# Capsule routing: two row gathers at a time, the table's tail behind the rows, no masked gram products

### Which function is being tuned?

```python
u = (emb_table[seq] @ s_w + s_b).reshape(b, 200, 4, 128).transpose(0, 2, 1, 3)
capsule_b = zeros((b, 4, 200))
for _ in range(3):
    capsule_b = where(seq == 0, -10000.0, capsule_b)   # masked items share evenly
    c = softmax(capsule_b, axis=1)
    v = squash(einsum('bks,bksd->bkd', c, u))
    capsule_b = capsule_b + einsum('bksd,bkd->bks', u, v)
w = softmax(einsum('bd,bkd->bk', emb_table[seq[:, -1]], v))
score = einsum('bk,bkd->bd', w, v) @ emb_table.T       # 512 x 12500
```

### What does the change do?

At most two row gathers are in flight: each waits for the last but one before it. The first four table pieces are sent as before, and the other 16 wait for all rows. ScalarE sends the constants and the parameters only when seq has landed. The `masked_gram` products are gone: a masked item's share enters the sums as a product with the table's row 0, and the even shares enter `bias_gram`'s product through the coefficients. In the last step the capsule products have half the columns. The projection's columns lie in the order of their use, and the bias is added to the first of three parts, where it had a fourth. The list of stages is new.

```diff
-PIECES_A_BLOCK = 2
+ROWS_UNDER_WAY = 2
...
+        def tiles_to(g, j):
+
+            return g * TILES + BLOCK_START[j] + BLOCK_TILES[j]
+
+        def wait_rows(engine, tiles):
+
+            for turn, landed in enumerate(rows_landed):
+                engine.wait_ge(landed, 16 * ((tiles - turn + ROWS_UNDER_WAY) // (ROWS_UNDER_WAY + 1)))
...
             for i in range(TABLE_PIECES):
-                if i >= EARLY_PIECES:
-                    b = (i - EARLY_PIECES) // PIECES_A_BLOCK
-                    sp.wait_ge(rows_landed[b], 16 * BLOCK_TILES[b % BLOCKS])
+                if i == EARLY_PIECES:
+                    wait_rows(sp, GROUPS * TILES)
                 sp.dma_start(tableT_sb[:, i * PIECE:(i + 1) * PIECE], tableT[:, i * PIECE:(i + 1) * PIECE]
                              ).then_inc(table_landed, 16)
...
-            for g in range(GROUPS):
-                for j in range(BLOCKS):
-                    for t in range(BLOCK_START[j], BLOCK_START[j] + BLOCK_TILES[j]):
-                        nc.gpsimd.indirect_dma_start(
-                            out=exact[:, g * TILES + t, 0, :], out_offset=None, in_=table,
-                            in_offset=bass.IndirectOffsetOnAxis(ap=index[:, g, t:t + 1], axis=0)
-                        ).then_inc(rows_landed[g * BLOCKS + j], 16)
+            for n in range(GROUPS * TILES):
+                g, t = divmod(n, TILES)
+                if n >= ROWS_UNDER_WAY:
+
+                    before = n - ROWS_UNDER_WAY
+                    pool.wait_ge(rows_landed[before % (ROWS_UNDER_WAY + 1)], 16 * (before // (ROWS_UNDER_WAY + 1) + 1))
+                nc.gpsimd.indirect_dma_start(
+                    out=exact[:, n, 0, :], out_offset=None, in_=table,
+                    in_offset=bass.IndirectOffsetOnAxis(ap=index[:, g, t:t + 1], axis=0)
+                ).then_inc(rows_landed[n % (ROWS_UNDER_WAY + 1)], 16)
...
+            act.add_instruction(mybir.InstLoadActFuncSet(name=nc.get_next_instruction_name(), act_func_set_id=EXP_LN_SET))
+            act.wait_ge(seq_landed, 16 * LIST_PARTS)
             act.dma_start(consts[:, :], consts_in).then_inc(consts_landed, 16)
             act.dma_start(params[:, :], params_in).then_inc(weights_landed, 16)
-            act.add_instruction(mybir.InstLoadActFuncSet(name=nc.get_next_instruction_name(), act_func_set_id=EXP_LN_SET))
...
+                elif stage == "shares":
+
+                    act.wait_ge(coef_parts_ready[g], i + 1)
+                    for h, row in ((0, P // 2), (1, 0)):
+                        here = masked_coef[row:row + 1, g * GROUP_USERS:(g + 1) * GROUP_USERS].rearrange("o (t h) -> o t h", h=HALVES)
+                        nc.scalar.copy(coef[g][row:row + 1, :].rearrange("o (t h k) -> o t h k", h=HALVES, k=K)[:, :, h, :],
+                                       here[:, :, h].unsqueeze(2).to_broadcast([1, TILES, K])).then_inc(shares_ready[g], 1)
...
                 if stage == "split_rest":
                     b, here = g * BLOCKS + i, tiles_of(g, i)
-                    dve.wait_ge(rows_landed[b], 16 * BLOCK_TILES[i])
+                    wait_rows(dve, tiles_to(g, i))
...
-            def masked_share(g):
-                for k in range(K):
-                    mm(both_ps[g][capsule(k), :], masked_coef[0:1, g * GROUP_USERS:(g + 1) * GROUP_USERS], masked_gram[0:1, k, :], True, False)
+            def both(i):
+                return 2 * D if i < STEPS - 1 else D
+
+            def masked_users(g):
+                return masked_coef[0:1, g * GROUP_USERS:(g + 1) * GROUP_USERS]
...
-            pe.wait_ge(grams_copied, 4)
-            for i in range(2):
-                mm(logits_ps[i][0:1, :], row0, w_gram[:, 2 * i:2 * i + 2, :].rearrange("d k e -> d (k e)"), True, False)
-                mm(logits_ps[i][0:1, :], ident[0:1, 0:1], bias_gram[0:1, 2 * i:2 * i + 2, :].rearrange("d k e -> d (k e)"), False, True
-                   ).then_inc(masked_gram_ready, 1)
...
                     for k in range(K):
-                        last = mm(both_ps[g][capsule(k), :], sums[g][:, 0:GROUP_USERS] if i == 0 else sums[g][:, capsule(k)],
-                                  w_gram[:, k, :], False, True)
+                        last = mm(both_ps[g][capsule(k), 0:both(i)], sums[g][:, 0:GROUP_USERS] if i == 0 else sums[g][:, capsule(k)],
+                                  w_gram[:, k, 0:both(i)], False, True)
...
-                    users = projT[g][:, :, :].rearrange("d i (k t h) -> d t i h k", k=K, h=HALVES)
+                    users = projT[g][:, :, :].rearrange("d i (t h k) -> d t i h k", k=K, h=HALVES)
                     for t in range(TILES):
                         for j in range(X_PARTS):
-                            last = mm(lg[:, t, 0:X_PARTS, :, :], partsT[:, g * TILES + t, j, :], users[:, t],
-                                      j == 0, j == X_PARTS - 1)
+                            last = mm(lg[:, t, :, :, :], partsT[:, g * TILES + t, j, :], users[:, t],
+                                      False, j == X_PARTS - 1)
...
+                elif stage == "masked_sum":
+
+                    mm(sums_ps[g][:, 0:COLS].rearrange("d (m k) -> d m k", k=K), row0[0:1, :],
+                       masked_users(g).unsqueeze(2).to_broadcast([1, GROUP_USERS, K]), True, False)
```

More of the change, by code:

```diff
@@ L46 @@
 C_PARTS = 2
-LOGIT_PARTS = X_PARTS + 1
 COEF_SCALE = 256
@@ L71 @@
 EARLY_PIECES = 4
-PIECES_A_BLOCK = 2
-PARAMS = {"w": K * D, "wT": K * D, "bias_all": K * D, "bias_rows": D, "bias_col": K, "row0": 1}
+ROWS_UNDER_WAY = 2
+PARAMS = {"w": K * D, "wT": K * D, "bias_all": K * D, "bias_rows": D, "bias_col": K, "row0": D}
 def constant_columns(users):
@@ L102 @@
 ORDER_TEXT = """
[L103 to L126, removed]
@@ L127 @@
-match_sum:1.2 score:0.3 attend:1.2 attention:1.2 least:1.2 score_copy:0.3 gain:1.2 final:1.2 final_copy:1.2
-score:1.4 score_copy:1.4 score:1.0 score_copy:1.0 score:1.2 score_copy:1.2 score:1.1 score:1.3 score_copy:1.1
-score_copy:1.3 score:1.5 score_copy:1.5 score:1.6 score_copy:1.6
+split_rest:0.0 split_low:0.0 turn:0.0 turn_copy_even:0.0 masked_first:0.0 turn_copy_odd:0.0 first:0.0 newest:0.0
+masked_first:1.0 newest_copy:0.0 split_rest:0.1 share_bias:0.0 split_low:0.1 share_bias:1.0 turn:0.1
@@ new lines @@
+turn_copy_even:0.1 first:0.1 turn_copy_odd:0.1 split_rest:0.2 split_low:0.2 first:0.2 turn:0.2 split_rest:0.3
+turn_copy_even:0.2 split_low:0.3 turn_copy_odd:0.2 first:0.3 turn:0.3 turn_copy_even:0.3 split_rest:0.4 first:0.4
+sum:0.0 split_low:0.4 capsules:0.0 turn:0.4 high:0.0 mid:0.0 low:0.0 spread_bias:0.0 square:0.0 turn_copy_odd:0.4
+turn_back:0.0 one_plus:0.0 log:0.0 length:0.0 back_copy:0.0 denominator:0.0 inverse:0.0 project:0.0 split_rest:1.0
+split_low:1.0 masked_sum:0.0 add_parts:0.0 first:1.0 turn:1.0 factor:0.0 turn_copy_even:1.0 spread_factor:0.0
@@ new lines @@
+turn_copy_odd:1.0 scale:0.0 peak:0.0 shift:0.0 exp:0.0 split_rest:1.1 split_low:1.1 total:0.0 turn:1.1 invert:0.0
+coefs:0.0 turn_copy_even:1.1 first:1.1 turn_copy_odd:1.1 coef_low:0.0 routes:0.0 shares:0.0 share_bias:0.1
+split_rest:1.2 split_low:1.2 sum:0.1 turn:1.2 turn_copy_even:1.2 split_rest:1.3 first:1.2 split_low:1.3 capsules:0.1
+turn_copy_odd:1.2 turn:1.3 high:0.1 mid:0.1 first:1.3 turn_copy_even:1.3 first:1.4 split_rest:1.4 spread_bias:0.1
+sum:1.0 split_low:1.4 square:0.1 capsules:1.0 one_plus:0.1 log:0.1 low:0.1 length:0.1 turn:1.4 denominator:0.1
@@ new lines @@
+high:1.0 mid:1.0 turn_back:0.1 low:1.0 square:1.0 turn_copy_odd:1.4 turn_back:1.0 spread_bias:1.0 log:1.0 one_plus:1.0
+inverse:0.1 back_copy:1.0 factor:0.1 length:1.0 project:1.0 back_copy:0.1 denominator:1.0 inverse:1.0 factor:1.0
+spread_factor:1.0 add_parts:1.0 project:0.1 scale:1.0 peak:1.0 spread_factor:0.1 shift:1.0 add_parts:0.1 exp:1.0
+masked_sum:1.0 masked_sum:0.1 total:1.0 invert:1.0 coefs:1.0 coef_low:1.0 scale:0.1 shares:1.0 routes:1.0
+accumulate:0.1 peak:0.1 shift:0.1 share_bias:1.1 exp:0.1 sum:1.1 total:0.1 capsules:1.1 invert:0.1 coefs:0.1
@@ new lines @@
+coef_low:0.1 high:1.1 routes:0.1 shares:0.1 mid:1.1 low:1.1 square:1.1 turn_back:1.1 log:1.1 one_plus:1.1 sum:0.2
+spread_bias:1.1 back_copy:1.1 length:1.1 project:1.1 denominator:1.1 inverse:1.1 factor:1.1 spread_factor:1.1
+add_parts:1.1 share_bias:0.2 capsules:0.2 scale:1.1 masked_sum:1.1 accumulate:1.1 square:0.2 peak:1.1 match:0.2
+log:0.2 shift:1.1 length:0.2 one_plus:0.2 exp:1.1 denominator:0.2 inverse:0.2 total:1.1 factor:0.2 attend:0.2
+invert:1.1 match_sum:0.2 coefs:1.1 least:0.2 coef_low:1.1 attention:0.2 routes:1.1 shares:1.1 gain:0.2 share_bias:1.2
@@ new lines @@
+sum:1.2 final:0.2 capsules:1.2 final_copy:0.2 score:0.0 square:1.2 one_plus:1.2 log:1.2 match:1.2 score:0.1 length:1.2
+score_copy:0.0 denominator:1.2 inverse:1.2 score:0.2 factor:1.2 score_copy:0.1 attend:1.2 match_sum:1.2 score_copy:0.2
+score:0.3 least:1.2 attention:1.2 score:0.4 score_copy:0.3 gain:1.2 score:0.5 score_copy:0.4 final:1.2 score_copy:0.5
```

(109 more changed lines are left out.)

### Where does the old version spend its time?

One profiled execution on the slowest core, in us unless ns is written; L12 is line 12 of the kernel. 1 busy time (PEld: TensorE's weight loads), 2 busy tenths in 40 slices (PEclk: granted clock), 3 DMA queues, 4 the chain that ended last, 5 costly groups with the idle time before them and its releaser, 6 DMA issues.

```text
span 143.6 us, 2593 instructions; the slowest of 8 cores (118.2 to 143.6 us)
## 1 busy us (share of the span) xinstructions
PE 77.5 (54%) x904; PEld 47.1 (33%) x904; DVE 47.6 (33%) x180; ACT 25.1 (18%) x78; POOL 31.9 (22%) x37
## 2 busy tenths in 40 slices
PE   0051983400000000039967896997997899968920
PEld 0041603300000000035756474963943754323100
DVE  1057314210000000018275845349575454330310
ACT  3041110000000000040330113223032304451210
POOL 0010577777777772000000000000000000000000
PEclk9999998555555555555595558555577558995995
DMA  4857026574968685410000000000000003151560
GB/s 112 224 167 202 21 55 179 116 207 131 250 145 229 147 206 155 123 52 5 0 0 5 0 5 2 0 2 5 0 5 0 5 0 133 61 206 52 200 240 24
DMA packets 6418, 13.17 MB, mean 92 GB/s; under 512 B 1264, under 2 KB 3056, under 8 KB 6400
## 3 DMA queue, kind: packets, MB, share of 16 engines
q1 hardware_dynamic: 5056, 9.65, 21.9%
q0 software_dynamic: 1056, 2.13, 7.2%
q10 hardware_dynamic: 288, 1.17, 3.0%
HBM read 9.75 MB, written 3.20 MB: 90 GB/s over the span
## 4 chain that ended last, share of the span: by engine, by line
PE 43%; another core or an unknown queue 28%; DVE 8%; issue 6%; ACT 5%; DMA 4%; DVEq 0%; SPq 0%; ACTq 0%
PE logits_ps L888 12%; PE capsules_bank L888 10%; PE turned L888 9%; PE sums_bank L888 6%; PE turned L955 5%; DMA seq<-in_seq 4%; ACT outst L574 1%; DVE top L640 1%; DVE keys L642 1%; PE sums_bank L998 1%; ACT squares L544 1%; DVE proj_rest L707 1%; DVE products L711 1%; ACT small L548 1%
## 5 line engine op out<-in xcount | busy, mean ns | idle before, releaser
L464 POOL DMA_INDIRECT exact<-in_table,index x32 | 30.6, 957 | 12.9 <-issue 8.4
L955 PE MATMUL turned<-ident,exact 128*128 128x128 bf16 x96 | 11.8, 308 | 37.6 <-ACT partsT L524 36.6
L955 PEld LDWEIGHTS turned<-ident,exact 128*128 128x128 bf16 x96 | 9.9, 145 | 39.0 <-issue 38.9
L696 DVE COPY partsT<-turned 128x384 f32<-128x384 f32 x8 | 4.5, 556 | 37.7 <-remote 32.5
L888 PE MATMUL turned<-tableT_sb,final 128*32 128x448 f32 (+1 forms) x112 | 15.4, 674 | 0.8 <-ACT final L568 0.5
L888 PE MATMUL logits_ps<-projT,partsT 128*128 128x24 bf16 x192 | 9.0, 219 | 0.6 <-ACT projT L554 0.6
L888 PEld LDWEIGHTS logits_ps<-projT,partsT 128*128 128x128 bf16 x192 | 8.7, 120 | 1.8 <-issue 1.8
L888 PE MATMUL logits_ps<-params 128*128 128x128 f32 x16 | 4.1, 440 | 7.9 <-DMA params<-in_params 7.9
L682 DVE TENSOR_TENSOR exact<-exact 128x512 f32<-128x512 f32 (+1 forms) x10 | 5.7, 575 | 7.5 <-DMA exact<-in_table,index 7.5
L528 ACT COPY newest_rows<-capsules_bank 128x256 f32<-128x256 f32 x1 | 0.4, 372 | 40.8 <-remote 40.8
L574 ACT COPY outst<-turned 128x448 f32<-128x448 f32 (+1 forms) x11 | 5.8, 527 | 8.1 <-PE turned L888 8.1
(11 more groups left out here) (116 smaller groups left out, 88.1 us busy)
## 6 DMA issues: line engine op xcount, KB each, us to landing
tableT_sb<-in_tableT SPq DMA_DIRECT2D x20, 312.5 KB
scores<-outst SPq DMA_DIRECT2D x12, 224.0 KB, 2.1
params<-in_params ACTq DMA_DIRECT2D x1, 834.5 KB, 6.3
exact<-in_table,index POOLq DMA_INDIRECT x32
scores<-outst SPq DMA_DIRECT2D x2, 218.5 KB, 3.6
consts<-in_consts ACTq DMA_DIRECT2D x1, 306.0 KB, 2.9
seq<-in_seq SPq DMA_DIRECT2D x2, 25.0 KB, 4.8
newest<-in_table,newest_index POOLq DMA_INDIRECT x1, 4.8
```

What stands on the lines that cost most here:

```text
L464: nc.gpsimd.indirect_dma_start(out=exact[:, g * TILES + t, 0, :], out_offset=None, in_=table, in_offset=bass.IndirectOffsetOnAxis(ap=index ...
L696: nc.vector.tensor_copy(partsT[:, at:at + PAIR, :, :].rearrange("d t i s -> d (t i s)").bitcast(F32), turned[1][:, 0:PAIR * TURN_WORDS]).t ...
L955: last = nc.tensor.transpose(dst[:, j * P:(j + 1) * P], part(g * TILES + pair * PAIR + j // X_PARTS, j % X_PARTS), ident16[:, :])
```

### How long did it take before?

| what | value |
|---|---|
| time, median of 3 runs | 146.6 us (146.08 to 149.26) |
| profiled execution, span of the slowest core (core 1) | 143.6 us |
| PE, PEld, DVE, ACT, POOL busy on core 1 | 77.5, 47.1, 47.6, 25.1, 31.9 us |
| PE busy on core 1, 30 to 62 us from the start | 0.00 us |
| DMA on core 1, 30 to 40 us from the start | 195 GB/s, engines busy 0.76 |
| first gather on core 1 starts, last gather's issue starts | 15.6 us, 53.7 us |
| products of `masked_gram` on core 1 | 48, 5.3 us |

### Did it help?

New time over old: 0.878, so faster.

The changed kernel takes 127.66 us (median; 126.89 to 128.04) against 146.9 us before it: a ratio of 0.878, with a 95% interval of 0.870 to 0.886. The predicted time was 110 us.

The account below looks back on a forecast made before the run. It took gathers, then TensorE, to bound die 1, and a standstill to bound die 0. Die 1 summed to 63.5 + 40 + 3 = 106 us; leftover stop on die 0 made it 110 us, range 102 to 130.

Parts of the forecast that it names:

- The standstill of die 0 goes away: On die 0, the stop was to go and the die follow die 1; a few microseconds might stay, giving 110 us.
- the unexplained 40.67 us: Wait in core 1's chain before the change, from 21.63 us to 62.3 us, that no engine's work explains.
- the table's tail alone would starve TensorE: Upper-range case on die 0: the stop runs from 61 to 87 us and the end is near 128 us.
- crowded transfers: Assumed reason for the 40.67 us stop: TensorE's supply of instructions or signals waits behind them; the change thins that traffic.
- one gather per 1.45 us, the last row at 61 us: Gathering with two in flight: 1.8 us each at first, 32 gathers in about 49 us, last row near 61 us.
- the work behind the last row, 40 us predicted: Die 1 from group 1's first capsules to the end: 48 us before, 40 us remaining after savings on products and projections.
- 7.5 us of products: Savings behind group 1's first capsules: about 3.5 us masked products, 2 us halved last-step products, some 2 us projections.
- The sum: Die 1's total: 63.5 + 40 + 3 = 106 us.
- Parameters behind seq: At the start, seq alone lands in 2 to 3 us; everything behind starts 4 us earlier, first gather about 11.6 us.
- The scores' wait of 3 us for the table: At the end, the table's last 5.0 MB last to 87 us and can hold the scores 3 us.

### Why the time came out above the prediction

**The main cause of the measured outcome.** Before, the cores of one die stood still for up to 40 us: TensorE's products came through one every 2 us or not at all, and the engines behind it waited for signals. What brought this about, on one die alone, was GpSimd sending its gathers right behind each other, one every 1.21 to 1.25 us. With the gathers and the table sent as before, and the rest of the change kept, one die still ended at 107.3 and the other at 137.3 us (140.15 us for the kernel); with nothing added to that but a pause behind each gather, so that one went out every 2.05 us, the dies ended at 129.1 and 130.8 us (133.76 us). The changed kernel lets GpSimd send at most two gathers ahead, which slows them to one per 1.76 us, and the die that had the standstill went from 142.5 to 125.4 us. With four allowed the standstill came back (107.7 and 138.6 us, 136.34 us for the kernel). The price of the cap is the rest of the outcome: on core 6 the last gather starts at 70.4 us instead of 56.1 us, on six of the eight cores TensorE stands 1.4 to 2.1 us until the last row has landed, and the die that never stood still went from 120.7 to 124.4 us.

**The standstill of die 0 goes away: right, almost.** The prediction had the unexplained 40.67 us go and die 0 follow die 1, with a few microseconds left over; the dies ended at 125.4 and 124.4 us, and on two cores of die 0 waits of 3.8 to 4.6 us without a releaser are left. Its case that the table's tail alone would starve TensorE and end near 128 us did not come; that the kernel took 127.66 us is chance as far as that case goes.

**Its reason was wrong.** The prediction laid the standstill to crowded transfers, behind which TensorE's instructions or signals would wait. With a gather every 2.05 us and the whole table at once the DMA engines were 98% busy for 12 us, four gathers were in flight, and the dies ended at 128.4 and 129.5 us. With four gathers allowed and the table held back, the engines were 21% busy and one die stood still. Nor does a transfer of instructions stand out: the one between 30 and 32 us, as TensorE was about to stop, took 1.1 us on core 4, which stood still, and 1.0 us on core 1, which did not. How gathers in quick succession hold up TensorE, the trace doesn't show.

**The first step that failed: one gather per 1.45 us, the last row at 61 us.** The last row landed at 73.3 us. A gather landed 2.55 us after its issue, near the 2.8 us that the prediction took (the row of the kernel before that it named has 3.9 us beside the table and no figure for a gather alone). But the next one of a pair isn't sent when the row has landed: GpSimd needs another 0.72 us, and a pair takes 3.3 us at best. Without the four early table pieces, the first gather started at 11.9 us and the last one at 65.4 us, 1.73 us for each; the last row landed at 68.4 us, and the kernel took 122.09 us. So the pace is some 7 of the 12 us. The other 4.9 us are the early pieces, behind which the third and the fourth gather stand; the prediction had allowed little for them (one gather per 1.8 us at first). The Trainium skill, DMA: Bandwidth & Descriptors, section Anatomy of one DMA — SWDGE (gpsimd) path, puts most of the time of a small transfer into a fixed part of about 2 us; the 2.4 to 2.6 us that a gather took at least on most cores here are of that size, a little above it.

**The second step that failed: the work behind the last row, 40 us predicted, 49.3 us measured** from group 1's first capsules on, on a core of die 1, where the kernel before had 48.0 us. The prediction took off 7.5 us of products, and TensorE is busy there 0.7 us longer than before, 37.1 us instead of 36.5. Over the whole kernel, on core 6, projections went from 9.0 to 5.8 us, more than the 2 us that were predicted to go; that is not the clock, as they took 5.9 us on core 3 at a granted clock of 0.63 and 5.8 us on core 6 at 0.98. The masked products only went from 5.8 us to 4.1 us of products in the sums, where 3.5 us were predicted to go. The halved products of the last step brought 0.7 us instead of 2 (`w_gram` and `bias_gram` with the coefficients: 9.8 us before, 9.1 us after); in the changed kernel one of half the width takes 0.42 us, one of full width 0.63 us. And these are sums over the whole kernel, of which only a part lies behind group 1's first capsules: before, 24 of the 48 masked products and 96 of the 192 projections. The new list puts 144 of the 192 projections there, because group 0's second step now comes that late, and all 14 score chunks behind the last capsules: 23.3 us from there to the end instead of 20.0 us. The routing in front of the scores became 2.0 us shorter, with TensorE busy 21.1 of its 26.0 us.

**The sum.** For a core without the standstill the prediction added up 63.5 us to group 1's first capsules, 40 us of work and 3 us of waiting for the table, 106 us; core 6 had 75.2, 49.3 and no such wait, 124.5 us.

**The last row sets the end.** Three runs differ in when the rows land and in little else, each read on one core that does not stand still:

| gathers | last row lands | core ends | between |
|---|---|---|---|
| four allowed | 58.4 us | 107.5 us | 49.1 us |
| two, no early table pieces | 68.4 us | 119.4 us | 51.0 us |
| two, as changed | 73.3 us | 124.5 us | 51.2 us |

The run with four allowed came near the predicted sum of 106 us, by an earlier row and longer work than predicted, and there the other die stood still.

**Parameters behind seq: right.** Seq landed after 3.07 us instead of 6.66 us on core 6, and the first gather started at 12.0 us, where 11.6 us was predicted. The scores' wait of 3 us for the table did not come: the last piece was sent by 83 us, and the scores began at 102 us.

### What carries over to other kernels?

When a cap ends a collision, price the cap itself: add the wake-up of the issuing engine to the landing time, multiply by the number of transfers, divide by the number allowed at once, and compare that with the time at which the last one is needed. When products are dropped, count only those that lie in the stretch that sets the end, and look for work that the new order puts into it. Where two dies run the same program and differ by a sixth, look for what the slow die waits for. Before a standstill is laid to bandwidth, look at the DMA share inside it: with four gathers allowed it was 21%. To tell a rhythm from a number in flight, change the one and hold the other: a pause behind each transfer did that here.

### What did the runs show of the hardware?

- Indirect gathers sent by GpSimd every 1.21 to 1.25 us held up TensorE on one die of the chip, with waits of 10 to 41 us on each of its cores; with four allowed the DMA engines were only a fifth busy meanwhile. The cores of the other die sent theirs as fast and ran on. With a gather every 2.05 us there was no such wait, and with two allowed at a time (3.3 to 3.5 us for a pair) only waits of 3.8 to 4.6 us on two cores of the changed kernel. Why it is one die, and which, stays open: it was die 0 in the profiled run of the kernel before, and die 1 in the nine runs of it made beside the experiments and in the kernels with four allowed and with gathers and table as before. Whether the gathers of one core alone would do it was not tried.
- Beside an unbroken table stream a gather of 64 KB took 9.0 us to land (median of core 1, 24 to 36 us, with the DMA engines 98% busy), alone 2.6 us.
- The granted clock did not set the time: in the changed kernel core 1 had 0.981 and core 0 had 0.676, and both spans are 124.7 us.
